# Expert routing done per batch inside the attention loop, with fixed expert regions and a token column

### Which function is being tuned?

```python
x = _layernorm(x + mamba(x))                  # state-space layer
x = _layernorm(x + cross_attention(x, ctx))   # 16 heads, 1601 keys of 64 channels
logits = einsum('bsd,de->bse', x, router_w) + router_b
top1 = argmax(softmax(logits))
out = zeros_like(x)
for i in range(8):
    h = einsum('bsd,df->bsf', x, w1[i]) + b1[i]        # 128 -> 1024
    a, g = split(h, 2)
    y = einsum('bsh,hd->bsd', a * sigmoid(g), w2[i]) + b2[i]   # 512 -> 128
    out += where(top1 == i, y, 0)
x = _layernorm(x + out)
```

### What was edited?

- Each expert gets a fixed region of 4096 rows (`ROOM`) in `x_slots`, so a token's slot needs only the running count of its expert. The logits of a batch lead at once to expert, rank (`rank`, a new round of the shared PSUM bank) and slot, in steps 39 to 48 of the attention loop, and GpSimd stores two tiles of rows per batch. The first iteration has no batch before it and stores to spare rows.
- A row has 129 columns; the last is the token's number. `x_slots` is filled with zero rows that carry a number beyond the last token (32 stores in the first stage, 4 before).
- The third stage routes only the last two tiles, then makes a table of tile addresses (`tile_at`), from which SyncE loads tiles into six buffers.
- ScalarE makes the high halves of w1, VectorE the low halves.
- In the tile loop VectorE adds the residual to each tile and takes its statistics; every three tiles get variance, root (ScalarE, with a change of its table and back), and the norm, and GpSimd stores them to the output rows by token number, leaving out numbers beyond the last token. `y_slots`, the return by indirect loads and the last pass over Y are gone.

The core of the diff (declarations and the setup of constants are left out):

```diff
 TE = NT + E - 1
+ROOM = NB * L
+SPARE = 2 * P
+ROUTE = 10
+SENT = 2 * 16
+ROW = D + 1
 ...
+def choose_expert(dve, pre, k):
+    if k == 1:
+        return dve.tensor_reduce(out=pre.best[:, :], in_=pre.lg[:, :, :], op=ALU.max, axis=AX.X)
+    if k == 2:
+        return dve.tensor_tensor(out=pre.low[:, :, :], in0=pre.lg[:, :, :], in1=pre.best[:, :].unsqueeze(2).to_broadcast([P, 2, E]), op=ALU.is_lt)
+    if k == 3:
+        return dve.scalar_tensor_tensor(out=pre.place[:, :, :], in0=pre.low[:, :, :], scalar=float(E),
+                                        in1=pre.num[:, 0:E].unsqueeze(1).to_broadcast([P, 2, E]), op0=ALU.mult, op1=ALU.add)
+    if k == 4:
+        return dve.tensor_reduce(out=pre.first[:, :], in_=pre.place[:, :, :], op=ALU.min, axis=AX.X)
+    return dve.tensor_tensor(out=pre.oh[:, :, :], in0=pre.num[:, 0:E].unsqueeze(1).to_broadcast([P, 2, E]),
+                             in1=pre.first[:, :].unsqueeze(2).to_broadcast([P, 2, E]), op=ALU.is_equal)
+def place_first(dve, pre, bank):
+    dve.tensor_tensor(out=pre.xsc[:, :, D], in0=pre.token[:, :], in1=pre.dump[:, :], op=ALU.add)
+    dve.tensor_tensor(out=pre.pos[:, 0, :], in0=bank[:, 0:E], in1=pre.run[:, :], op=ALU.add)
+    return dve.scalar_tensor_tensor(out=pre.mid[:, :], in0=bank[:, 2 * E:3 * E], scalar=pre.live[:, 0:1], in1=pre.run[:, :],
+                                    op0=ALU.mult, op1=ALU.add)
+def place_second(dve, pre, bank):
+    dve.tensor_tensor(out=pre.pos[:, 1, :], in0=bank[:, E:2 * E], in1=pre.mid[:, :], op=ALU.add)
+    return dve.scalar_tensor_tensor(out=pre.run[:, :], in0=bank[:, 3 * E:4 * E], scalar=pre.live[:, 0:1], in1=pre.mid[:, :],
+                                    op0=ALU.mult, op1=ALU.add)
+def make_slot(dve, pre, k):
+    if k == 7:
+        return dve.tensor_tensor(out=pre.sel[:, :, :], in0=pre.pos[:, :, :], in1=pre.oh[:, :, :], op=ALU.mult)
+    if k == 8:
+        return dve.tensor_reduce(out=pre.slotf[:, :], in_=pre.sel[:, :, :], op=ALU.add, axis=AX.X)
+    if k == 9:
+        return dve.scalar_tensor_tensor(out=pre.slot[:, :], in0=pre.slotf[:, :], scalar=pre.live[:, 0:1], in1=pre.dump[:, :],
+                                        op0=ALU.mult, op1=ALU.add)
+    dve.memset(pre.live[:, :], 1.0)
+    dve.memset(pre.dump[:, :], 0.0)
+    return dve.tensor_scalar(pre.token[:, :], pre.token[:, :], float(2 * P), None, ALU.add)
+def send_rows(pool, pre):
+    for t in range(2):
+        at = bass.IndirectOffsetOnAxis(ap=pre.slot[:, t:t + 1], axis=0)
+        pool.indirect_dma_start(pre.x_slots[:, :], at, pre.xsc[:, t, :], None).then_inc(pre.sems["scattered"], 16)
 ...
+            v = pre.x_slots[0:E * ROOM, :].rearrange("(p t) c -> p t c", p=P)
+            for q in range(E * ROOM // P // 8):
+                sp.dma_start(v[:, 8 * q:8 * q + 8, :], zero[:, :, :]).then_inc(pre.sems["slots_zeroed"], 16)
 ...
-          35: ("max", 3), 38: ("logit", 0), 43: ("norm", 2), 48: ("max", 4)}
+          35: ("max", 3), 38: ("logit", 0), 43: ("norm", 2), 44: ("rank", 0), 48: ("max", 4)}
+CHOOSE_AT, SLOT_AT = 38, 44
 ...
+                        pool.tensor_tensor(out=pre.xsc[:, :, 0:D], in0=xs[:, :, :], in1=unit_col[:, 0:1].unsqueeze(2).to_broadcast([P, 2, D]),
+                                           op=ALU.mult).then_inc(S["xsc_ready"], 1)
+                    if g == G4 - 1:
+                        pool.wait_ge(pre.sems["routed"], b * ROUTE + 9)
+                        pool.wait_ge(S["xsc_ready"], b + 1)
+                        pool.sem_inc(S["sending"], 1)
+                        send_rows(pool, pre)
                     pool.wait_ge(stack_in[g], b * 64 + 128)
                     pool.wait_ge(S["scores"], b * HALVES + 2 * KT * (g + 1))
                     spread_q(g, b * 4 + g + 5)
                     pool.wait_ge(S["pv"], pv_done(b, KT * g + KT - 1))
                     spread_v(g, b * (4 * KT) + KT * (g + 5))
+                pool.wait_ge(pre.sems["scattered"], b * SENT + SENT)
+                pool.sem_inc(pre.sems["sent"], 1)
 ...
+                elif kind == "rank":
+                    pe.wait_ge(pre.sems["routed"], b * ROUTE + 5)
+                    for t, m in enumerate((pre.tri, pre.allone)):
+                        last = pe.matmul(bank[:, 2 * E * t:2 * E * t + 2 * E], m[:, :], pre.oh[:, :, :].rearrange("p t e -> p (t e)"),
+                                         start=True, stop=True)
 ...
                 elif kind == "logit":
-                    dve.tensor_copy(pre.logits[:, bass.ds(b * 2, 2), :], ps_x[:, 0:2 * E].rearrange("p (t e) -> p t e", e=E)).then_inc(S["bank_free"], 1)
+                    dve.tensor_tensor(out=pre.lg[:, :, :], in0=ps_x[:, 0:2 * E].rearrange("p (t e) -> p t e", e=E),
+                                      in1=pre.br[:, :].unsqueeze(1).to_broadcast([P, 2, E]), op=ALU.add).then_inc(S["bank_free"], 1)
+                elif kind == "rank":
+                    dve.wait_ge(pre.sems["sent"], b + 1)
+                    place_first(dve, pre, ps_x).then_inc(pre.sems["routed"], 1)
+                    dve.wait_ge(pre.sems["routed"], b * ROUTE + 6)
+                    place_second(dve, pre, ps_x).then_inc(S["bank_free"], 1)
                 elif kind == "norm":
                     v = ps_x[:, 0:L].rearrange("p (t h c) -> p t h c", t=2, h=HG)
 ...
+            def route(b, k):
+                if k == 1:
+                    dve.wait_ge(S["bank_free"], round_of(b, "logit", 0))
+                elif k == 7:
+                    dve.wait_ge(S["bank_free"], round_of(b, "rank", 0))
+                else:
+                    dve.wait_ge(pre.sems["routed"], b * ROUTE + k - 1)
+                (choose_expert if k < 6 else make_slot)(dve, pre, k).then_inc(pre.sems["routed"], 1)
 ...
+                        if CHOOSE_AT < step <= CHOOSE_AT + 5:
+                            route(b, step - CHOOSE_AT)
+                        if SLOT_AT < step <= SLOT_AT + 4:
+                            route(b, step - SLOT_AT + 6)
 ...
         @block.sync
         def _(sp):
 ...
-            sp.wait_ge(S["scattered"], 16 * NT)
-            for k in range(UT):
-                sp.dma_start(xt[:, k, :], x_slots[P * k:P * k + P, :]).then_inc(xt_in[k], 16)
-                sp.sem_inc(y_out[k], 16)
+            sp.wait_ge(S["slots_ready"], 1)
+            sp.wait_ge(pre.sems["scattered"], ALL_SENT)
             def load(n, k):
-                sp.wait_ge(S["xt_ps"], n + 1)
-                sp.dma_start(xt[:, k, :], x_slots[bass.ds(((n + UT) % TE) * P, P), :]).then_inc(xt_in[k], 16)
 ...
-            for n in range(UT):
+                at = sp.value_load(tile_at[0:1, bass.ds(n, 1)], min_val=0, max_val=E * ROOM // P)
+                sp.dma_start(xt[:, k, :], x_tiles[bass.ds(at, 1), :, :].rearrange("o p d -> (o p) d")).then_inc(xt_in[k], 16)
+            for n in range(XB):
                 load(n, n)
-                if n >= 2:
-                    store(n - 2, n - 2)
-            with sp.Fori(0, (TE - UT) // BODY) as i:
+            with sp.Fori(0, (TE - UT) // BODY - 1) as i:
                 for m in range(BODY):
-                    n = i * BODY + UT + m
-                    load(n, m % UT)
 ...
+                    n = i * BODY + XB + m
+                    sp.wait_ge(S["y_sb"], i * BODY + m + 1)
+                    load(n, m)
+            for n in range(TE - UT, TE):
+                sp.wait_ge(S["y_sb"], n - XB + 1)
+                load(n, n % XB)
+            sp.wait_ge(S["y_sb"], TE - XB + 1)
+            sp.dma_start(xt[:, TE % XB, :], x_tiles[0, :, :]).then_inc(xt_in[TE % XB], 16)
+            sp.wait_ge(xt_in[TE % XB], 16 * (TE // XB + 1))
 ...
         @block.gpsimd
         def _(pool):
 ...
-            pool.wait_ge(pre.sems["slots_zeroed"], 64)
-            pool.wait_ge(S["slots_ready"], 1)
-            for t in range(NT):
-                pool.indirect_dma_start(x_slots[:, :], bass.IndirectOffsetOnAxis(ap=slot[:, t:t + 1], axis=0),
-                                        X[:, PAD + t, :], None).then_inc(S["scattered"], 16)
-            for k in range(UT):
-                pool.wait_ge(y_out[k], 16 * (TE // UT + 1))
-            for t in range(NT):
-                pool.indirect_dma_start(Y[:, t, :], None, y_slots[:, :],
-                                        bass.IndirectOffsetOnAxis(ap=slot[:, t:t + 1], axis=0)).then_inc(gathered[t // GT], 16)
+            pool.tensor_copy(pre.xsc[:, :, 0:D], X[:, PAD + NT - 2:PAD + NT, :]).then_inc(S["set_done"], 1)
+            pool.wait_ge(S["set_done"], 2)
+            pool.wait_ge(pre.sems["routed"], NB * ROUTE + 9)
+            send_rows(pool, pre)
+            for g in range(TE // UT):
+                pool.wait_ge(S["z_done"], g + 2)
+                for n in range(UT * g, UT * g + UT):
+                    pool.indirect_dma_start(rows_out, bass.IndirectOffsetOnAxis(ap=idt[:, n:n + 1], axis=0), zn[:, n % XB, :], None,
+                                            bounds_check=NB * L - 1, oob_is_err=False).then_inc(z_out[n % XB], 16)
```

(152 more changed lines are left out.)

161 lines of the change are left out of this document (63 added, 98 removed).

### What did one profiled run look like?

The page is one execution under the profiler, slowest core; times in us unless marked ns, Lnnn a source line. Parts: engine busy times, 40 slices in busy tenths (PEclk is TensorE's granted clock), DMA queues, the critical chain, the costliest instruction groups (busy, mean ns, idle before and its releaser), DMA issues. The chain is left out here.

```text
span 2355.2 us, 48800 instructions
## 1 busy us (share of the span) xinstructions
PE 1984.0 (84%) x13818; PEld 1371.0 (58%) x13819; DVE 1770.1 (75%) x3589; ACT 1307.8 (56%) x2625; POOL 862.4 (37%) x1296
## 2 busy tenths in 40 slices
PE   3665666648999999999999999999999999609990
PEld 2554545535666666666666666666666666406660
DVE  6999999987777777777777777777777777632225
ACT  3544444422666666666666666666666666402331
POOL 4555555554223323323333242333234233250005
PEclk8778787765999999999999999999999999858995
DMA  7000000002112112111111022021121112210112
GB/s 157 1 1 0 0 0 1 1 14 56 35 30 49 31 31 43 37 31 36 41 32 38 21 47 44 19 49 31 31 49 31 31 37 43 62 42 24 29 29 75
DMA packets 93142, 80.01 MB, mean 34 GB/s; under 512 B 61349, under 2 KB 83502, under 8 KB 93102
## 3 DMA queue, kind: packets, MB, share of 16 engines
q1 hardware_dynamic: 91054, 75.35, 14.8%
q0 software_dynamic: 2048, 4.20, 0.6%
HBM read 21.37 MB, written 9.31 MB: 13 GB/s over the span
## 5 line engine op out<-in xcount | busy, mean ns | idle before, releaser
L1465 DVE TENSOR_REDUCE mx<-ps_m 128x1 f32<-128x400 f32 (+1 forms) x2093 | 1072.6, 567 | 337.5 <-PE ps_m L1285 336.3
L1416 ACT ACTIVATE pT<-ps_s 128x512 f32<-128x512 f32 (+1 forms) x1664 | 862.4, 601 | 326.9 <-PE ps_s L1328 288.8
L1285 PE MATMUL ps_m<-stack,qblk 96*128 96x400 f32 (+1 forms) x2093 | 764.9, 374 | 9.2 <-issue 4.5
L1328 PE MATMUL ps_s<-qblk,stack 97*128 97x512 f32 (+1 forms) x1664 | 687.6, 413 | 12.6 <-ACT pT L1416 12.3
L1285 PEld LDWEIGHTS ps_m<-stack,qblk 96*128 96x128 f32 x2093 | 395.5, 191 | 200.1 <-DVE mx L1465 151.3
L1297 PE MATMUL ps_o<-pT,V 128*32 128x256 f32 (+1 forms) x6672 | 447.0, 385 | 0.0
L1328 PEld LDWEIGHTS ps_s<-qblk,stack 97*128 97x128 f32 (+1 forms) x1664 | 308.6, 185 | 128.3 <-ACT pT L1416 70.7
L1171 POOL TENSOR_TENSOR qblk<-stack,own 96x1024 fp32r<-96x1024 f32 x68 | 128.9, 1895 | 567.2 <-DMA stack<-parts 343.3
L1297 PEld LDWEIGHTS ps_o<-pT,V 128*32 128x32 f32 (+1 forms) x6672 | 174.2, 109 | 159.6 <-ACT pT L1416 57.9
L294 POOL TENSOR_TENSOR dB<-du,b_sb 128x1024 f32<-128x1024 f32 x56 | 172.8, 3085 | 74.4 <-ACT b_sb L492 65.7
L1164 POOL TENSOR_TENSOR parts<-kq,unit_col 128x1601 fp32r<-128x1601 f32 (+1 forms) x32 | 55.4, 1732 | 392.1 <-ACT kq L1368 390.8
(11 more groups left out here) (286 smaller groups left out, 2079.7 us busy)
## 6 DMA issues: line engine op xcount, KB each, us to landing
stack<-parts SPq DMA_DIRECT2D x136, 232.1 KB, 3.4
stack<-parts SPq DMA_DIRECT2D x68, 200.1 KB, 2.7
keys<-in_ctx_dram SPq DMA_DIRECT2D x18, 384.0 KB
w<-in_L_ffn_w_dram SPq DMA_DIRECT2D x8, 512.0 KB, 6.7
xt<-x_slots SPq DMA_DIRECT2D x42, 64.0 KB, 1.8
x_slots<-zero SPq DMA_DIRECT2D x4, 624.0 KB, 11.0
y_slots<-yt SPq DMA_DIRECT2D x39, 64.0 KB, 1.5
stack<-parts SPq DMA_DIRECT2D x68, 32.0 KB, 2.3
```

Source lines behind the costliest of these rows:

```text
L1285: pe.matmul(ps_m[:, m_buf(w), 0:cols], qblk[0:SR, g, head, P * tile:P * tile + P], stack[0:SR, g, k0:k0 + cols], start=True, stop=True).th ...
L1328: pe.matmul(ps_s[0:r, half % 3, :, :], stack[0:SR + 1, g, P * kt:P * kt + r], qblk[0:SR + 1, g, 2 * i:2 * i + 2, :], start=True, stop=True ...
L1416: act.activation(pT[0:r, step % (2 * PAIRED), 2 * i:2 * i + 2, :], ps_s[0:r, half % 3, :, :], ACT.Exp, scale=DK ** -0.5).then_inc(S["exps" ...
L1465: dve.reduce_max(mx[:, par, u // 4, quarter:quarter + 1], ps_m[:, m_buf(w), 0:QUARTER[quarter][1]], AX.X).then_inc(S["reduced"], 1)
```

### What were the times without the change?

| what | value |
|---|---|
| median of 3 runs | 2363.7 us |
| profiled execution | 2357.95 us |
| span of its core | 2355.2 us |
| TensorE busy | 1984.0 us (84%) |
| VectorE busy | 1770.1 us (75%) |
| ScalarE busy | 1307.8 us (56%) |
| GpSimd busy | 862.4 us (37%) |
| mean granted TensorE clock | 0.909 |

### What was expected?

Two stretches after the attention loop were taken as bound by neither TensorE nor data volume, but by routing and serial GpSimd indirect DMAs; the tile loop as TensorE-bound. 2363.7 - 44 - 42 + 2 + 16 = about 2296 us, range 2278 to 2316.

### Faster or slower?

Run time went down by 3.2%.

The changed kernel takes 2285.2 us (median of 4 runs, 2284.76 to 2291.35); the kernel before took 2362.81 us beside it. The ratio is 0.968, 95% interval 0.9661 to 0.97. The profiled execution's span went from 2355.2 to 2280.9 us, 74.3 us less.

| stretch | before | after | change |
|---|---|---|---|
| start to the first residual of the attention loop | 586.0 | 585.6 | -0.4 |
| attention loop, 16 batches | 1454.6 | 1467.5 | +12.9 |
| last residual of attention to the first up matmul of the experts | 76.6 | 28.9 | -47.7 |
| tile loop, first to last tile's up matmul | 177.5 | 177.9 | +0.4 |
| last tile's up matmul to the end | 60.5 | 21.0 | -39.5 |

The account below looks back on a forecast made before the run.

Parts of the forecast that it names:

- The start of the expert stage: After the attention loop: first expert matmul about 26 us after the attention stage, near 2071, so 44 us gained.
- the low halves of w1: After the attention loop: left on the path before the experts, eight times 1212 ns on VectorE.
- The end: Last group after the tile loop: add, statistics, norm, scatters and landing take 11 us instead of 53, so 42 gained.
- the landing: At the kernel's end, after the last three scatters: about 2.5 us of the 11 us.
- The tile loop: Between the two stretches: stays TensorE-bound, added VectorE, ScalarE and GpSimd work fits in 4.52 us per tile; 2 us put on.
- The attention loop: Some 16 small VectorE operations per batch make 3 us, plus two matmuls, partly hidden: 1 us per batch, 16 in all.
- The forecast's way to the other side: Attention loop so tightly coupled that each batch pays more than 5.5 us, making 2372 us; slower was given 0.02.
- Filling 17 MB of slots: First stage: zeroing 17 MB lies under it, where DMA is nearly idle; no time added.

### Why was the prediction right, and where its terms were off?

The forecast was 2296 us (range 2278 to 2316), faster with 0.97; 2285.2 us was measured. The terms of the forecast add up to 68 us of gain. The profiled executions show 74.3 us, in which errors of +3.7, -2.5, +1.6 and +3.1 us partly offset each other (they are taken one by one below; 0.4 us came from the first stage). From the median that the forecast starts from, 2363.7 us, it is 78.5 us.

**The main cause** is that 64 indirect DMAs, issued one after another by GpSimd, most of them about 1.27 us apart, while TensorE had nothing to do, left the path. With the 32 stores to the slots put back after the attention loop (and one for a spare tile), the routing still being done per batch, the kernel took 2329.11 us, 43.9 us more than the change. Of this, 36.8 us are the stretch from the last residual of attention to the first up matmul of the experts; the rest is mostly a tile loop at the lower clock for longer (4.0), a later end (2.6) and a longer first stage (2.5), which no row ties to the stores. With the 32 indirect loads of the return put back alone it took 2325.73 us, 40.5 more, 40.2 of it in the last stretch. The whole change gained 77.6 us, after paying 12.9 us (in the profiled execution) in the attention loop. Each issue keeps GpSimd busy for about 0.97 us, with 0.30 us to the next. The Trainium skill, DMA: Bandwidth & Descriptors, section SWDGE vs HWDGE vs iDMA, says that the descriptors of DMAs issued from GpSimd are computed by software on its core. The trace agrees with that: the issue occupied GpSimd, and the busy share of the core's 16 DMA engines in that stretch was only 0.22.

**The start of the expert stage** was put at 44 us of gain, from the stores and from routing two tiles with small operations; it was 47.7 us. The mechanism held, and the step that ended last was among those the forecast had left on the path, the low halves of w1 (8.04 us of the chain for seven of them). The size was off by 4 us: the first expert matmul came 23.4 us after the last row of the attention stage was normed, where 26 were forecast, and 71.7 before, where the forecast had reckoned with the load of the first tile and not with the first up matmul. From the last residual, where the 47.7 us are counted, 36.8 are the stores (65.7 us to the first up matmul with them put back, against 28.9); the other 10.9 are left for the shorter routing and the rest of the change there, which was not taken apart.

**The end** was put at 42 us, from 53 us after the last matmul to 11; it was 39.5 us between the last tile's first up matmul and the end. Two things were missed. After the last down projection it took 13.1 us (2267.8 to 2280.9), not 11. The term that was too small is the landing, 2.5 us: the last store was issued by 2275.9 and had landed at 2277.0, but GpSimd then ran the DRAIN instruction that closes its program, 3.4 us from 2277.3, and the kernel ends with it. In the kernel before, GpSimd's DRAIN (20.4 us from 2329.7) was over before the last output store had landed. With the 32 stores back after the loop the DRAIN took 5.9 us, which is that kernel's later end. And ScalarE's change of table and VectorE's work on the group before the last now stand in front of the last down projection, as the chain of waits of the changed kernel shows:

```profile
2261.80 0.59 ACT aT L1920
2262.41 1.28 ACT L1924
2263.70 0.21 ACT e_lnv L1926
...
2264.98 0.86 DVE out_rows L2026 x3
...
2265.90 0.21 DVE z_rows L2009
2266.11 0.27 issue
2266.37 0.32 PE e_ps_y L1875
```

From the last tile's first up matmul to the end of its down projection it is 7.9 us (2259.9 to 2267.8) where it was 7.3 before. In the steady loop the same work hides; at the end the projection waits for it.

**The tile loop** was put at +2 us and gave +0.4. In 150 us of it TensorE stayed busy 150.00 us, while VectorE rose from 42.36 to 72.79 us, ScalarE from 45.10 to 74.54 and GpSimd from 0 to 26.54: all of it ran in idle time. With residual and norm taken out of the loop again it took 178.2 us, against 177.9.

**The attention loop** was put at +16 us, as VectorE's 3 us of small operations per batch partly hidden; it was +12.9. The size was near by luck, the reason mostly wrong: VectorE's busy time is not what the loop pays for. In each batch two places account for most of the cost, as the same stretch of the traces shows. The rank matmuls lengthen TensorE's own work by 0.36 us per batch, 5.8 us in all; with them, their PSUM round and TensorE's wait for them left out, the loop took 1462.5 us instead of 1467.5. TensorE was already busy 1435.58 of 1454.60 us in this loop, so its own extra instructions count nearly in full. The second place is one score unit, which starts 0.28 us late in each batch, 4.5 us in all: it waits for a reduction of VectorE, and two of the 16 routing operations now stand in front of that reduction. With all the operations and their signals left out, the delay is gone and the loop took 1462.1 us. The other operations of the batch delay no unit of TensorE by more than 0.06 us, except perhaps at a third place, a unit that starts 0.11 us late behind a slower addition on VectorE (1.8 us in all, cause open). So of VectorE's 28 us of new work, what counts is mainly the two operations in this one place.

Whether the operations themselves or their waits and signals make the delay was not separated. With bare signal instructions in place of the operations, 0.15 of the 0.28 us stayed, and the loop took 1466.7 us. But a bare signal is an instruction of its own, while the signal of an operation is carried by it, and that kernel also had one more wait instruction on TensorE in each batch, which cost 0.10 us. The Trainium skill, VectorE: DVE Perf Modes, section The DRAIN you can't avoid, reports that a semaphore after each of eight copies on VectorE costs nothing extra. No run here shows it for operations that carry their signals.

The forecast's way to the other side, an attention loop that pays over 5.5 us per batch and ends at 2372 us, did not come: it paid 0.8. Its sum was off as well: with the forecast's own terms, 84 us of gain are used up at 5.25 us per batch, 5.5 us give 2368 us, and 2372 takes 5.8. GpSimd's stores, which it named, cost at most about 1 us in all: with them out of the loop it took 1466.6 us, 0.9 less, and three kernels with nearly the same loop lie 0.7 us apart. In the batch looked at, 6.6 us of GpSimd's waiting for data still stood behind them. Filling 17 MB of slots lay under the first stage, which ended at 585.6 us against 586.0.

### What carries over to other kernels?

Price a serial chain of GpSimd-issued DMAs by its count times the distance of two issues, and ask where in the kernel GpSimd waits anyway: moved there, 1.3 us per store on the path became at most about 1 us for all 32. In a loop that TensorE fills to 99%, count new work first by TensorE's own instructions, then by what is put in front of an operation of VectorE that TensorE waits for, and only then by VectorE's busy time. A run that takes something out should put nothing in, and where it must, the trace has to say what the addition cost. Where post-processing is folded into a pipelined loop, look at the last iteration, in which nothing is left to hide it.

### What did the runs show of the hardware?

The tile loop starts at the lower clock level (granted 0.50, which is 1.2 GHz) after the stretch in which TensorE has little to do, and how long it stays there differs between kernels that are alike in this stretch. With one trace of each, it is open whether the difference belongs to the kernel or to the execution. In the changed kernel the clock was back at 2.4 GHz 18 us after the first up matmul; in the one without rank matmuls it was not. Windows of the two, 18 us and then 9 us from that matmul:

```profile
2082.00:2100.00 18.00, 18.00 (x43) 10.82 (x44) 2.66 (x6) 3.32 (x7) 0.00 (x0) 0.50 0.02 5
2100.00:2109.00 9.00, 9.00 (x45) 6.02 (x45) 4.48 (x17) 2.72 (x6) 0.00 (x0) 0.99 0.07 15
```

```profile
2078.00:2096.00 18.00, 18.00 (x43) 10.82 (x44) 2.65 (x6) 3.32 (x7) 0.00 (x0) 0.50 0.02 5
2096.00:2105.00 9.00, 9.00 (x27) 5.68 (x26) 1.90 (x8) 1.75 (x4) 0.00 (x0) 0.53 0.03 7
```

In the second stretch the granted clock is 0.53 against 0.99, which over 9 us is 4.1 us of work at full speed not done: an estimate that fits the tile loop's 181.8 us instead of 177.9. The traces fall into two groups. The tile loop took 177.5 to 178.2 us in the kernel before, in the change, with the return as before, with the units spread as before and with bare signals for the operations, and 181.7 to 181.9 us without the rank matmuls, without operations and signals, and with the stores after the loop. In the kernel without the rank matmuls that took back most of the 5 us that the attention loop had gained there, which is why these runs are compared by the length of the loop and not by their totals. What decides the moment was not tried.

An indirect store issued by GpSimd took 1.96 or 1.97 us instead of 0.97 while VectorE was making the low halves of w1 (128x1024, fp32). In the kernel before these were three stores between 2073.4 and 2079.9 us, with VectorE at the low halves from 2071.1 to 2080.2; the next store took 0.97 us again. With the stores put back after the loop it was three more, at 1.97, within VectorE's 2070.6 to 2079.7. The traces show that the two go together; the reason was not tried.
